# A threshold search on VectorE: the xor that prepares the next two candidates moves from behind its own group's count to behind the other group's choice

**Profile.** How to read it: one execution, slowest core, us unless ns; L and a number is a source line. 1 busy time by engine, 2 the same in 40 slices (tenths; PEclk the granted TensorE clock), 3 DMA queues, 4 the chain that set the end, 5 groups by cost and what they waited for, 6 DMA issues and landing times.

```text
span 1133.4 us, 26906 instructions
## 1 busy us (share of the span) xinstructions
PE 976.8 (86%) x7874; PEld 721.3 (64%) x7875; DVE 964.9 (85%) x2202; ACT 795.8 (70%) x2151; POOL 714.4 (63%) x1173
## 2 busy tenths in 40 slices
PE   7999999999999999999856754423599999999994
PEld 6989888888888889888422332303455555555552
DVE  4999999999999999999777788889777777777773
ACT  3559999899899989989864478705556556555552
POOL 7776668778787877878449940000156666676664
PEclk9999999999999999999978865556989999999998
DMA  5546777777677777776483100000145545455441
GB/s 173 158 141 227 254 243 246 243 251 259 236 257 244 250 248 249 257 241 229 199 341 111 37 1 0 1 0 1 31 139 166 168 166 165 160 176 164 169 148 42
DMA packets 59325, 192.45 MB, mean 170 GB/s; under 512 B 10462, under 2 KB 10462, under 8 KB 59232
## 3 DMA queue, kind: packets, MB, share of 16 engines
q1 hardware_dynamic: 42912, 143.30, 36.8%
q0 software_dynamic: 16320, 47.98, 12.9%
HBM read 103.43 MB, written 93.32 MB: 174 GB/s over the span
## 4 chain that ended last, share of the span: by engine, by line
PE 55%; DVE 15%; issue 12%; POOL 10%; ACT 4%; DVEq 1%; POOLq 1%; DMA 1%; SPq 0%; ACTq 0%
PE bank L1453 8%; PE q_banks L1467 6%; PE q_banks L1469 6%; PE q_banks L1468 6%; PE bank L1491 4%; PE q_banks L1491 4%; POOL big L638 3%; POOL qT L603 2%; PE bank L1671 2%; PE q_banks L1693 2%; PE q_banks L1694 2%; PE q_banks L1695 2%; PE bank L1695 2%; PE bank L1693 2%; PE bank L1694 2%
## 5 line engine op out<-in xcount | busy, mean ns | idle before, releaser
L1467 PE MATMUL q_banks<-w_hi,y_pair 128*128 128x200 f16 x1024 | 258.0, 252 | 1.2 <-DVE y_pair L965 1.1
L1468 PE MATMUL q_banks<-w_lo,y_pair 128*128 128x200 f16 x1024 | 258.0, 252 | 0.0
L1469 PE MATMUL q_banks<-w_hi,y_pair 128*128 128x200 f16 x1024 | 258.0, 252 | 0.0
L638 POOL DMA_INDIRECT big<-out_dram,idx_g x104 | 106.6, 1025 | 173.1 <-issue 170.9
L701 ACT ACTIVATE squares<-big,mvx 128x512 f16<-128x512 f32 x256 | 183.7, 724 | 13.2 <-DVE big L976 12.9
L965 DVE TENSOR_TENSOR y_pair<-bank,y_pair 128x512 f16<-128x512 f32 x256 | 175.0, 684 | 19.3 <-ACT y_pair L694 18.7
L694 ACT ACTIVATE y_pair<-bank 128x512 f16<-128x512 f32 x256 | 153.0, 597 | 50.4 <-PE bank L1453 49.7
L1453 PE MATMUL bank<-ident,y 128*128 128x128 f32 x1024 | 155.2, 275 | 1.6 <-POOL y L477 1.3
L1453 PEld LDWEIGHTS bank<-ident,y 128*128 128x128 f32 x1024 | 126.1, 141 | 47.2 <-POOL y L477 3.2
L955 DVE BATCH_NORM_STATS2 stats<-big 128x6 f32<-128x512 f32 x220 | 150.0, 683 | 0.0
L629 POOL DMA_INDIRECT out_dram<-big,idx_s x100 | 102.1, 1021 | 71.8 <-issue 69.6
(11 more groups left out here) (300 smaller groups left out, 2635.9 us busy)
## 6 DMA issues: line engine op xcount, KB each, us to landing
big<-in_L_attn_x_dram SPq DMA_DIRECT2D x128, 512.0 KB, 4.3
out_dram<-big SPq DMA_DIRECT2D x128, 512.0 KB, 2.9
big<-in_L_ffn_experts_dram SPq DMA_DIRECT2D x8, 1024.0 KB, 5.4
big<-out_dram,idx_g POOLq DMA_INDIRECT x104, 3.4
out_dram<-big,idx_s POOLq DMA_INDIRECT x100, 2.8
big<-in_L_attn_wo_dram SPq DMA_DIRECT2D x2, 128.0 KB, 2.8
big<-in_L_attn_wq_dram SPq DMA_DIRECT2D x1, 128.0 KB, 2.6
big<-in_L_attn_wk_dram SPq DMA_DIRECT2D x1, 128.0 KB, 2.8
```

The lines of the kernel that those rows point to most:

```text
L638: pool.indirect_dma_start(xg[:, j], None, rows, bass.IndirectOffsetOnAxis(ap=idx_g[:, j:j + 1], axis=0), bounds_check=B * N - 1, oob_is_er ...
L1467: nc.tensor.matmul(o, y_hi[:, k % 4, f], w_hi[:, c, w], start=c == 0, stop=False)
L1468: nc.tensor.matmul(o, y_hi[:, k % 4, f], w_lo[:, c, w], start=False, stop=False)
L1469: ins = nc.tensor.matmul(o, y_lo[:, k % 4, f], w_hi[:, c, w], start=False, stop=c == CH - 1)
```

**Old kernel.**

| | before |
|---|---|
| median of 3 runs | 1133.95 us (1132.69 to 1135.32) |
| profiled execution, its own time | 1135.13 us |
| its span in the profile | 1133.4 us |
| busy: PE, DVE, ACT, POOL | 86%, 85%, 70%, 63% |
| the 60 counts of the search | 664.1 to 727 us, about 5.5% of the span |
| busy in 664.2 to 727.8 us: PE, DVE, ACT, POOL | 28.27, 56.25, 52.93, 9.34 us of 63.60 |
| granted TensorE clock in that stretch | 0.52 |

**Computes.**

```python
x = x + attention(layernorm(x))
gates = sinkhorn(layernorm(x) @ gate_w)          # 8 iterations, in logarithms
gate_values, routed_idx = top_k(gates.T, m)      # per batch (8) and expert (8)
hard = (gate_values > 0.5)
gate_values = hard + gate_values - stop_gradient(gate_values)
out = zeros_like(x)
out[b, routed_idx] = (routed @ experts) * gate_values
x = x + out
```

**Modification.** The xor leaves `count` and becomes a function of its own. For group 1 the xor of round n now stands behind group 0's choice of round n; for group 0 the xor of round n + 1 stands behind group 1's choice of round n. The first xor of group 0 stays behind its first count, and the last one of group 1 stands between the last two choices. The numbers of counts, xors and choices, their operands and their semaphores stay the same.

```diff
                 V.tensor_scalar(junk[:, g * C + NA:(g + 1) * C], gT[:, g * C + NA:(g + 1) * C], c_f[:, g:g + 1],
                                 NA / 2 - CAP / 4, ALU.is_ge, ALU.add, accum_out=cnt[:, g:g + 1]).then_inc(s_cnt[g], 1)
+
+            def next_candidates(g, n):
+
                 V.tensor_tensor(up_down[:, 2 * g:2 * g + 2], cand[:, g:g + 1].to_broadcast([P, 2]),
                                 bits_x[:, bass.ds(n * 2, 2)], ALU.bitwise_xor).then_inc(s_ud[g], 1)
 
...
-            for g in range(2):
-                count(g, 0)
+            def round_of_groups(n):
+
+                update(0, n)
+                next_candidates(1, n)
+                count(0, n + 1)
+                update(1, n)
+                next_candidates(0, n + 1)
+                count(1, n + 1)
+
+            count(0, 0)
+            next_candidates(0, 0)
+            count(1, 0)
             with dve.Fori(0, (BITS - 2) // 4) as r:
                 for i in range(4):
-                    for g in range(2):
-                        update(g, r * 4 + i)
-                        count(g, r * 4 + i + 1)
-            for g in range(2):
-                update(g, BITS - 2)
-                count(g, BITS - 1)
-            for g in range(2):
-                update(g, BITS - 1)
+                    round_of_groups(r * 4 + i)
+            round_of_groups(BITS - 2)
+            update(0, BITS - 1)
+            next_candidates(1, BITS - 1)
+            update(1, BITS - 1)
```

**Effect.** Run time stayed within half a per cent, down by 0.32%.

The kernel took 1130.32 us (median of 12 runs, 1128.83 to 1131.95) against 1133.99 us for the kernel before (median of 12, 1132.36 to 1135.32). The ratio is 0.9968 with a 95% interval of 0.9960 to 0.9976: faster by 3.6 us, with 2.7 to 4.5 us inside the interval. The profiled execution took 1130.31 us, its span is 1128.6 us.

The account below looks back on a forecast made before the run. The prediction took VectorE to bound the search at 1.05 us a step; 0.07 us less, 60 times, is 4.2 us, giving about 1129.8 us. It predicted 1130.0 us, range 1127.8 to 1134.0.

Parts of the forecast that it names:

- VectorE sets the pace of the search, not ScalarE or TensorE: Search: VectorE steps every 1.05 us; ScalarE idles 0.17 us per count, TensorE's total is there about 0.56 us early.
- The xor's price on the path is 0.07 us: Between a count's sum and the other group's choice: the chain of waits gives the xor 0.07 us.
- What the xor took from the path is time on the engine: VectorE between sum and choice: the xor is on the path, and moving it takes 0.07 us away there.
- The gap behind the choice has room, and the xor does not delay the count: VectorE between choice and next count: xor enters while the choice finishes, leaves before the count's release; idle 0.12 us after choice.
- The prediction's way to a slower kernel: Gap behind the choice: each count released about 0.15 us later against 0.07 won, about 1139 us; slower given 0.09.
- 60 times 0.07 us, 4.2 us, all of it in the time: Whole search: 0.07 us saved 60 times, 4.2 us, all in the time since what follows waits for the search's end.

**Why the prediction of about 4 us faster was right, and where its sum was a little large.**

The main cause: the xor held VectorE for 0.07 us between the reading of a count's sum and the other group's choice, once in each step, at a place where the engine was the limit. It now runs in the 0.40 us for which the next count waits for that choice anyway. With a spare xor put back in the old place the kernel took 1134.05 us, as slow as before the change (1133.78 us in the same session), although the moved xor stayed where it is now; with a spare xor in the new place it took 1130.30 us, as fast as the changed kernel (1130.32 us).

Point by point:

- **VectorE sets the pace of the search, not ScalarE or TensorE.** Right. With the step 0.07 us shorter, ScalarE kept 6.3 us of its 10.2 us of idle time, and in a step of the changed kernel TensorE's last product ended at 700.33, 0.41 us before the choice that needs it entered at 700.74.
- **The xor's price on the path is 0.07 us, not the 0.156 us that its row lasts in the mean.** Right. The operations overlap, and the chain of waits gave what one adds. With four spare xors in the gap the engine took 0.07 us for each. By the Trainium skill, Vector Engine (DVE) Microarchitecture Reference, section Measured stream behaviour on trn2, an operation costs about 75 ns of its own after the queue's overlap, beside about 1 ns per column; the traces here, with 0.07 us for two columns, agree.
- **What the xor took from the path is time on the engine.** Right. With a spare xor in the old place VectorE's sequencer (the part that hands the engine its instructions) had passed the choice's last wait 0.23 us before the engine came to the reading of the sum (700.66 and 700.89), and yet the choice entered 0.08 us behind that reading, not beside it. An empty instruction at the old place, 60 times, left the 57 steps from the third count to the sixtieth at 56.42 us, as they were without it.
- **The gap behind the choice has room, and the xor does not delay the count.** Right. The count started 0.39 to 0.40 us behind the choice with no xor, one or two between them, and 0.54 us behind it with five. The prediction's way to a slower kernel was that an operation in the gap delays the count. At 0.07 us for an operation the second xor would then have cost about 4 us more; it cost nothing measurable.
- **60 times 0.07 us, 4.2 us, all of it in the time.** The mechanism was right, the number of times a little large. Of the 60 choices the first and the last wait for TensorE's total, so they gain nothing: the first enters 0.15 us behind the reading of the sum (0.14 us before the change), and the last waits 0.35 us for TensorE (0.34 us before). The last but one enters earlier, but only the last choice follows it, and that one waits. At the six places where the loop jumps back, a step took 1.08 to 1.11 us before and takes 1.03 to 1.08 us now, 0.03 to 0.05 us less each. The other 51 steps gained 0.07 us. Together that is the 3.87 us by which the 57 steps became shorter. The time fell by 3.67 us between the medians, 2.7 to 4.5 us by the interval.

The last choice, in the timeline of the changed kernel:

```profile
722.19 0.28 DVE L1170 TENSOR_SCALAR cand<-bank,up_down 128x1 f32<-128x1 f32 x1 [0.35 <-PE bank L1606]
```

A step at a place where the loop jumps back, in the same timeline:

```profile
703.69 0.08 DVE L1154 DVE_READ_ACCUMULATOR qT<-y_pair,cand 128x1 f16 x1
703.75 0.28 DVE L1170 TENSOR_SCALAR cand<-bank,up_down 128x1 f32<-128x1 f32 x1
```

and the chain of waits just before it:

```profile
703.43 0.06 DVEq L1185
703.49 0.05 issue
703.54 0.02 DVEq L1165
703.56 0.05 issue
703.61 0.02 DVEq L1167
703.63 0.05 issue
703.68 0.02 DVEq L1169
```

Here VectorE's sequencer comes back from the loop's line (L1185), goes through the three waits of the choice at 0.07 us each, and is through at 703.70, when the engine has already come to the reading of the sum. So the choice enters 0.06 us behind that reading. At the six places it entered 0.09 to 0.12 us behind it before the change and enters 0.05 to 0.09 us behind it now, so 0.02 to 0.04 us of the 0.07 us are lost to the sequencer. In two steps without a jump the sequencer was through 0.34 to 0.35 us before the reading of the sum (at 701.38 for 701.73, at 702.37 for 702.71).

**What to carry to other kernels.**

In this kernel the stretch in which VectorE's next count waited for the result of its own choice was free for a small operation that did not need that choice. Look for such a stretch, and move small work there from places where the engine runs without a pause. Price the move by what the chain of waits gives an operation (0.07 us here), not by its row (0.156 us), and find the room from the starts of the two dependent instructions (0.40 us here: enough for this choice and two xors, by the estimate three, not for five). Then count only the passes in which that engine really was the limit: the first and the last two choices gave nothing here, and the loop's jumps a little over half.

**What the runs showed of the hardware that was not expected.**

- With a second xor in the gap, the count did not wait for the row in front of it to end: it started at 700.62, while the row of that xor ended at 700.63. That the choice of 0.27 us let the xor behind it in, here after 0.19 us, had been expected.
- Behind the 60 counts of the search come counts over all 1024 columns of a group (128x1024 on VectorE). The second of them started 1.84 us after the first in the profile of the changed kernel and in that with the empty instruction, but 1.47 us after it in the profiles of the kernel before, of the one with a spare xor in the old place and of the two with one and four spare xors in the gap. In the changed kernel it stands as

```profile
724.22 1.28 DVE L1195 TENSOR_SCALAR_CACHE_REDUCE qT<-y_pair,cand 128x1024 f16<-128x1024 f32 x1 [0.49 <-DVE succ L1201]
```

  The 0.37 us come once in each of the two profiled executions and are a tenth of the gain. What makes them was not tried and stays open.
